# Reordered items of a hand-written schedule: statistics squares, a variance product and edge scaling, 8 cores

**Profiler page.** One profiled execution on the slowest core, in us unless ns is written; L12 is line 12 of the kernel. 1 busy time (PEld: TensorE's weight loads), 2 busy tenths in 40 slices (PEclk: granted clock), 3 DMA queues, 4 the chain that ended last, 5 costly groups with the idle time before them and its releaser, 6 DMA issues.

```text
span 314.2 us, 4064 instructions; the slowest of 8 cores (308.6 to 314.2 us)
## 1 busy us (share of the span) xinstructions
PE 253.0 (81%) x1244; PEld 132.2 (42%) x1244; DVE 224.2 (71%) x448; ACT 184.2 (59%) x324; POOL 90.9 (29%) x139
## 2 busy tenths in 40 slices
PE   0051806998999599995699999999999998999970
PEld 0041803644454245553245554545555553534430
DVE  0878598468999964783796799959676567953334
ACT  2532526427666635477546978976767687745560
POOL 3839293004330011640203441311040402224210
PEclk9999999999999969999979999999999999999997
DMA  7998621047747704434911644675446814675765
GB/s 171 301 321 216 202 79 51 0 177 209 229 149 212 217 8 149 139 90 142 290 37 43 115 157 88 192 166 172 82 95 175 189 32 72 122 140 109 123 100 151
DMA packets 29746, 44.87 MB, mean 143 GB/s; under 512 B 7258, under 2 KB 25912, under 8 KB 29725
## 3 DMA queue, kind: packets, MB, share of 16 engines
q1 hardware_dynamic: 24717, 33.65, 34.4%
q0 software_dynamic: 5008, 10.97, 19.7%
HBM read 13.69 MB, written 19.24 MB: 105 GB/s over the span
## 4 chain that ended last, share of the span: by engine, by line
PE 38%; issue 19%; DVE 14%; DMA 12%; SPq 6%; ACT 6%; POOL 4%; ACTq 0%; POOLq 0%; DVEq 0%
PE ps_md L1450 20%; DMA stg<-in_xP 5%; PE ps_md L1343 4%; PE ps_nums L1343 4%; SPq L606 4%; DMA xin<-in_xP 4%; PE ps_nums L1419 3%; DVE ef L1084 2%; DMA edge<-arena 2%; POOL edge L654 2%; SPq L660 1%; PE ps_nums L1316 1%; PE ps_nums L1349 1%; PE ps_md L1349 1%; ACT x L897 1%
## 5 line engine op out<-in xcount | busy, mean ns | idle before, releaser
L1450 PE MATMUL ps_md<-hl,w 128*128 128x448 f16 (+1 forms) x378 | 80.2, 357 | 2.5 <-DVE w L1179 2.5
L606 POOL DMA_DIRECT2D sh<-hl x84 | 40.5, 491 | 99.5 <-PE ps_md L1450 88.9
L1450 PE MATMUL ps_md<-sh,w 128*128 128x448 f16 (+3 forms) x294 | 64.2, 358 | 4.8 <-ACT x L897 4.6
L1450 PEld LDWEIGHTS ps_md<-hl,w 128*128 128x128 f16 x378 | 37.2, 99 | 38.8 <-DVE w L1179 2.9
L897 ACT ACTIVATE x<-ps_md,yb 128x448 f32<-128x448 f32 x42 | 26.4, 628 | 41.2 <-PE ps_md L1450 25.8
L1450 PEld LDWEIGHTS ps_md<-sh,w 128*128 128x128 f16 (+1 forms) x294 | 28.3, 99 | 37.2 <-ACT x L897 7.1
L1251 DVE TENSOR_TENSOR_SCAN held<-x 128x464 f32<-128x464 f32 x30 | 31.5, 1105 | 0.0
L1343 PE MATMUL ps_md<-held,arena 128*128 128x448 f32 x60 | 26.7, 553 | 2.1 <-ACT arena L940 1.0
L1343 PE MATMUL ps_nums<-held,arena 128*128 128x448 f32 x60 | 26.8, 556 | 0.4 <-DVE held L1292 0.3
L1260 DVE TENSOR_TENSOR_SCAN held<-xq 128x464 f32<-128x464 f32 x21 | 22.0, 1103 | 2.4 <-DMA out_xP<-held 2.3
L755 POOL DMA_DIRECT2D out_xP<-held x10 | 9.3, 928 | 47.0 <-DVE held L1284 24.6
(11 more groups left out here) (189 smaller groups left out, 411.4 us busy)
## 6 DMA issues: line engine op xcount, KB each, us to landing
out_xP<-x SPq DMA_DIRECT2D x13, 696.0 KB, 5.2
out_xP<-held POOLq DMA_DIRECT2D x10, 696.0 KB, 6.6
xin<-in_xP SPq DMA_DIRECT2D x9, 672.0 KB, 6.4
sh<-hl SPq DMA_DIRECT2D x84, 56.0 KB, 2.5
held<-in_xP SPq DMA_DIRECT2D x4, 672.0 KB, 13.8
out_xP<-arena POOLq DMA_DIRECT2D x3, 696.0 KB, 6.4
hl<-stg SPq DMA_DIRECT2D x3, 672.0 KB, 5.2
sh<-hl SPq DMA_DIRECT2D x56, 28.0 KB, 2.5
```

The source lines that it names most:

```text
L606: eng.dma_start(sh[row:row + EACH, SLOT[c], parts, 2:2 + CPX], hl[place:P:SHIFT_PERIOD, tiles, src_parts, a:a + CPX]).then_inc(ready[SLOT[ ...
L1450: last = nc.tensor.matmul(ps_m[m % 2][:, 0:CPX + e], w16[0:k_rows, f, wpart, n * P:(n + 1) * P], rhs, start=(t == 0), stop=(t == len(terms ...
```

**Timings so far.**

| | us |
|---|---|
| median of 3 runs (315.10 to 316.53) | 315.98 |
| the profiled execution | 316.31 |
| its span on the slowest core (core 1) | 314.2 |
| spans of the eight cores | 308.6 to 314.2 |
| TensorE busy | 253.0 (81%) |
| VectorE busy | 224.2 (71%) |
| ScalarE busy | 184.2 (59%) |
| GpSimd busy | 90.9 (29%) |

**Computes.**

```
def _gn(v): 32 groups of channels; mean and variance over (H, W, channels of the group)
# block 0
g   = _gn(x)
xs  = g with each channel shifted vertically by one of (-2,-1,0,1,2,1,0,-1) rows
x_h = xs @ w_h + b_h ;  x_c = g @ w_c + b_c
a   = softmax over 3 of (gelu(mean(2*x_h + x_c) @ w_r1 + b_r1) @ w_r2 + b_r2)
x1  = x + (x_h*(a0+a1) + x_c*a2) @ w_p + b_p
# block 1
y   = _gn(x1)
s   = window sum of 5 along W of y ;      num = window sum of 20 along channels of s*s
d   = window sum of 5 along W of y*y ;    den = (window sum of 20 along channels of d) * norm
out = x1 + num / den
```

**Modification.** Only the order of items changes, and one item is divided in two. In the first image's last chunks `read:6`, `moments0` and `lost` go behind `keep:4.1`; `norm0` and `split:1` behind `project:5.1`; `place:1` behind `project:5.2`; `gate` (with `shift0` and `shift:2`) behind `project:6.1`. On ScalarE `stat:5.1` now stands ahead of the gated weights, `stat:6.1` moves behind `fold:2` and `stat:6.2` behind `fold:3`. `vsum:0` goes behind `fold:4`; `vprod:0` behind `project:0.0`; `rs2:0`, `escale:0` and `edge:0` behind `keep:0.0`, so behind `window:4`; `escale:1`, `project:0.1` and `keep:0.1` come ahead of `energy:4` and `tile:0.0`; `project:0.2` comes ahead of `tile:0.1`. In the last round ScalarE issues the logarithm (`logs`), then `escale:d+1`, then the exponential (`exps`, new); the first `dens` waits for each bank singly and takes the banks in the order 0, 2, 1.

```
-            "read:6 z:3.0 window:3 project:4.0 z:3.1 keep:4.0 z:3.2 moments0 lost project:4.1 keep:4.1 project:4.2 "
+            "z:3.0 window:3 project:4.0 z:3.1 keep:4.0 z:3.2 project:4.1 keep:4.1 read:6 moments0 lost project:4.2 "
             "keep:4.2 ssq:3 store:4",
-            "project:5.0 keep:5.0 norm0 split:1 project:5.1 stat:4.0 stat:4.1 stat:4.2 keep:5.1 place:1 project:5.2 hidden "
+            "project:5.0 keep:5.0 project:5.1 norm0 split:1 stat:4.0 stat:4.1 stat:4.2 keep:5.1 project:5.2 place:1 hidden "
             "keep:5.2 store:5 edges:0 energy:3",
-            "pads0 project:6.0 stat:5.0 keep:6.0 gate shift0 shift:2 project:6.1 keep:6.1 stat:5.1 stat:5.2 "
-            "project:6.2 stat:6.0 stat:6.1 keep:6.2 bias store:6 edges:1",
+            "pads0 project:6.0 stat:5.0 keep:6.0 stat:5.1 project:6.1 gate shift0 shift:2 stat:5.2 keep:6.1 "
+            "stat:6.0 project:6.2 keep:6.2 bias store:6 edges:1",
         )
         ROUND_BOTH = (
-            "staged cols fold:0 stat:6.2 fold:1 fold:2 vsum:0 fold:3 fold:4 vprod:0 rs2:0 escale:0 fold:5 z:4.0 z:4.1 z:4.2 "
-            "edge:0 clear window:4 project:0.0 keep:0.0 energy:4 escale:1 tile:0.0 project:0.1 keep:0.1 edge:1 ssq:4 "
-            "z:5.0 tile:0.1 z:5.1 z:5.2 window:5 project:0.2 keep:0.2 apart1 tile:0.2 ssq:5 edges:2",
+            "staged cols fold:0 fold:1 fold:2 stat:6.1 fold:3 stat:6.2 fold:4 vsum:0 fold:5 z:4.0 z:4.1 z:4.2 clear window:4 "
+            "project:0.0 vprod:0 keep:0.0 rs2:0 escale:0 edge:0 escale:1 project:0.1 keep:0.1 energy:4 "
+            "tile:0.0 edge:1 ssq:4 project:0.2 keep:0.2 apart1 z:5.0 tile:0.1 z:5.1 z:5.2 window:5 tile:0.2 ssq:5 edges:2",
...
-        ) + tuple(f"edges:{d + 2} escale:{d + 1} dens:{d} logs:{d} nums:{d} edge:{d + 1} ratio:{d} " +
+        ) + tuple(f"edges:{d + 2} dens:{d} logs:{d} escale:{d + 1} exps:{d} nums:{d} edge:{d + 1} ratio:{d} " +
...
+                elif what == "exps":
+
+                    r = ratio_all(c)
                     act.wait_ge(s_ln, GM + c - CHUNKS + 1)
                     nc.scalar.activation(r, r, ACT.Exp, scale=-1.0).then_inc(s_rec, 1)
...
-                    pe.wait_ge(s_ln, GM + c - CHUNKS)
-                    for n in range(KT):
-                        own_channels(c, n, 1)
+                        for n, free in ((0, 0), (2, GM - 1), (1, GM)):
+                            wait(pe, s_ln, free)
+                            own_channels(c, n, 1)
+                    else:
+                        pe.wait_ge(s_ln, GM + c - CHUNKS)
+                        for n in range(KT):
+                            own_channels(c, n, 1)
```

**Outcome.** Faster: a run takes 3.4% less time than it did.

| | before | after |
|---|---|---|
| median, same chip (4 runs each) | 316.25 (315.1 to 317.12) | 305.32 (304.65 to 306.3) |
| ratio of the times | | 0.9659 [0.9615, 0.9703] |
| the profiled execution | 316.31 | 304.88 |
| its span on the slowest core | 314.2 (core 1) | 302.7 (core 1) |
| spans of the eight cores | 308.6 to 314.2 | 296.6 to 302.7 |

The kernel is 10.9 us faster by the medians, 11.4 us by the two profiled executions; 12.0 us were forecast. Core 1 is the slowest in both profiles, so its rows can be laid side by side. First the slowest and the fastest core of the kernel after, span and mean granted clock.

What follows compares the result with a forecast made beforehand. TensorE bounds the steady part, with losses to idle time and half clock ahead of it and short waits behind. 9.8 us up to tile:0.0 plus 2.2 in the last round make 12.0: 304.0 us, range 301.8 to 308.0.

Steps and rivals of the forecast that it cites:

- Step 1: At project:4.2, read:6 behind keep:4.1: idle 0.35 us instead of 4.04, full clock, 6.7 us ahead by its end.
- step 2: At norm0, moved behind project:5.1: VectorE's moments end at 115.6, so norm0 starts 3.5 us sooner.
- Step 3: From hidden to the gates: hidden 6.4 us sooner in all, 0.5 given back at the gate, 5.9 us won.
- Steps 4 and 5: In the folds: fewer squares bring ScalarE's fold:0 7.6 us sooner; vprod:0 moved, project:0.0's last three matmuls end 10.5 us sooner.
- Step 6: At tile:0.0: a new 2.4 us wait, rs2:0 being behind window:4; tile and project:0.1 done with 9.8 us won.
- Step 7: The steady part, TensorE bound, keeps its length and moves forward by 9.8 us.
- Step 8: In the last round, logarithm, exponential and ratio come sooner: 2.2 us taken, 4.7 at most.
- The rival of the falling clock: TensorE's clock falls in front of tile:0.0, costing 1.8 to 3 us: 306.4, chance 0.2.
- the signs that the prediction had named for being wrong: Half-clock tile:0.0, VectorE waiting over 1 us for ScalarE in folds, TensorE idle between 160 and 250, last round unchanged.
- The other rivals: Edge copies bind the last round: 306.2, chance 0.15; VectorE or ScalarE holds the folds: 307 to 309, chance 0.1.

Runs made afterwards that it cites:

- experiment 1: The kernel before with only read:6, moments0 and lost moved behind keep:4.1: 315.85 us against 316.37, ratio 0.9988.
- experiment 2: The kernel before with read:6, moments0 and lost behind keep:4.1, and norm0, split:1 and place:1 each one project later: 312.52 us against 317.57, ratio 0.984.
- experiment 8: The kernel after with window:4 moved from behind fold:5 to behind bias: 304.05 us against 317.57, ratio 0.9565; again 302.84 against 316.39, ratio 0.9558.
- Experiment 6: The kernel after with vprod:0 alone put back ahead of fold:5: 308.24 us against 317.57, ratio 0.9712.
- Experiments 8 and 9: The run of experiment 8, and the same with vsum:0 also moved behind fold:5: the latter 302.38 us against 316.39, ratio 0.9541.
- experiment 5: The kernel before with the last round's new order of logs, escale and exps alone, first dens as before: 313.82 us against 316.37, ratio 0.9943.
- experiment 4: The kernel before with the new order of the folds and the second image's start alone, stat:6.1 taken along: 312.46 us against 316.37, ratio 0.9875.

**Why the prediction came out as it did.**

The predicted 304.0 us stands against 305.32 measured, inside the range of 301.8 to 308.0. On core 1, which the sum was made for, 12.0 forecast stands against 11.4.

- **Step 1** held in the trace: 0.25 us of idle for 0.35, full clock, `norm0` at 115.84 for 115.6. By itself it is worth nothing (experiment 1), which the working did not say; it held only together with step 2 (experiment 2).
- **Step 2's 3.5 us** is the gain of core 1, and the mis-sized term for the others. From the end of `project:4.1` to `norm0` the eight cores took 9.4 to 13.0 us before (mean 11.3) and 9.52 to 9.55 after: 1.8 us on the mean of the cores, 3.5 on core 1, nothing on core 3. The prediction let the fast cores' lead in span cover this. But in the kernel after all cores take the same time from there on within 2.5 us, and the slowest is the one whose `project:4.1` ends last: core 1 (106.3) in the first profiled execution, core 0 (107.0) in the second (that of experiment 8), the first ones ending at 101.8 and 102.9. To the last group of TensorE the mean of the cores gained 10.8 us, which is what the medians show (10.9).
- **Step 3**: `hidden` at 119.68 for 119.5, `fold:0` at 132.13 for 131.8.
- **Steps 4 and 5**: ScalarE reached `fold:0` at 136.90 for 137.1; the last three matmuls of `project:0.0` ended at 145.3 for 145.5, their wait 1.00 for 1.5 us. Experiment 6 gives the move of `vprod:0` some 1.7 us of the 10.5.
- **Step 6**: the new wait came as predicted, 2.35 us for 2.4, ended by the edge split, at 150.95 for 151.4: 10.3 us won instead of 9.8. Experiments 8 and 9 confirm its cause: `window:4` out of the chain, and it is 0.24.
- **Step 7 failed**: "keeps its length". It gave back 1.0 us on core 1, 0.72 of it in one wait at 208.63 for a split of edges. VectorE, core 1, of the kernel before and then of the kernel after:

```profile
212.07 3.16 DVE L1260 TENSOR_TENSOR_SCAN held<-xin 128x464 f32<-128x464 f32 x3 [3.42 <-DMA out_xP<-held]
...
216.16 1.20 DVE L1277 TENSOR_TENSOR edge<-edge 64x928 bf16<-64x928 f32 x1
```

```profile
203.11 3.15 DVE L1263 TENSOR_TENSOR_SCAN held<-xin 128x464 f32<-128x464 f32 x3 [3.98 <-DMA out_xP<-held]
...
207.19 1.19 DVE L1280 TENSOR_TENSOR edge<-edge 64x928 bf16<-64x928 f32 x1
```

  The split stands behind an `energy` that waits for the DMA of an output, in both kernels. TensorE was fully busy there before, but the split ended at 217.36 and the tile that needs it started at 218.06: the slack of this chain was 0.70 us, where the prediction had read 9 us of slack from VectorE's share of busy time. TensorE then came 10.3 us sooner and this chain only 9.0, as its DMA was issued 9.5 us sooner (195.85 for 205.37) and landed 7.2 us after its issue instead of 6.7. Cores 1, 3 and 7 have this wait with 0.5 to 0.8 us; the cores that were held up by the low clock at `tile:0.0` (below) came later and have none.
- **Step 8** was sized low for core 1: 2.74 us for 2.2. On the mean of the cores it is right: from the near-channel matmuls of `dens:7` to the last group they take 38.7 us before, 36.2 and 36.6 in the two executions of the kernel after. Alone (experiment 5) it gave 1.8 to 2.55. Of the thirteen groups from `nums:7` to `nums:13` nine took 2.49 us before (released late), in the kernel after two.
- **The end**: 0.65 us more from the last `ratio` to the end of the span, a term the sum did not have. On core 1 the misses of steps 6, 7, 8 and the end are +0.5, -1.0, +0.5 and -0.65 us; that they nearly cancel is luck. So is part of the fit to the medians, since the sum of core 1 holds 1.7 us in step 2 that the mean of the cores did not have.
- **The rival of the falling clock** happened, though not on core 1. With the idle time of step 7, that makes two of the signs that the prediction had named for being wrong. TensorE's timeline on core 0 and on core 4 of the kernel after:

```profile
148.07 1.83 PE L1346 MATMUL ps_md<-held,arena 128*128 128x448 f32 x2 [2.35 <-DVE edge L1280]
...
151.62 1.50 PE L1453 MATMUL ps_md<-sh,w 128*128 128x450 f16 x7
```

```profile
147.19 1.34 PE L1346 MATMUL ps_md<-held,arena 128*128 128x448 f32 x2 [2.35 <-DVE edge L1280]
...
150.57 1.77 PE L1453 MATMUL ps_md<-sh,w 128*128 128x450 f16 x7
```

The tile takes 3.4 to 3.6 us there (start to start) instead of 2.00. Cores 0, 4 and 6 show it in this execution (core 5 in part of the project behind), cores 3, 4 and 6 in the second (cores 1 and 7 in part), behind the same two waits (1.00 and 2.35 us) as the cores that stay at 2.4 GHz. The price at the tile was near the 1.8 us of the prediction: core 0 starts its next project 3.55 us behind the start of the tile, core 1 2.00. But not all of it is left behind the steady part: the cores with the fall reach `dens:7` 145.1 to 145.5 us behind their `project:4.1`, those without 144.0 to 144.6, since the former run without the wait of 0.72 us. So it costs 0.9 us by the means, and not on the slowest core of either execution. In experiments 8 and 9, with 0.24 us in front of the tile, no core fell. With five of eight cores in the kernel after on that chip, that is an estimated 0.6 of the 1.6 us left open there (5/8 of 0.9); the rest stays open.

The Trainium skill, "TensorE: Matmul & The Clock Gate", section "What's actually happening", says that an idle stretch halves the clock. The trace agrees only in part. The same wait lets the clock fall on some cores and not on others: 3.05 us on six of eight (experiment 1), 3.40 us on seven of eight (experiment 6), 2.35 us at the tile on three of eight in full, and on none of the six that have it in experiment 4.

The prediction had read the fall before from core 1 alone. There a wait of 3.18 us before `vprod:0` left the clock up, and it fell at `tile:0.0`; the line of `fold:5` between them:

```profile
148.68 1.62 PE L1419 MATMUL ps_nums<-arena,xin 128*128 128x384 f16 x9
```

Only core 0 was like it. On the other six cores of the kernel before the clock fell right behind that wait (3.17 to 3.21 us), at `fold:5` and `project:0.0`, and their `tile:0.0` ran at full clock. So waits of 2.46 and 0.57 us went with a fall at the tile on two cores only, and on the other six the half clock that the change took away was the one behind the wait for `vprod:0`. Those six also waited 1.4 us for VectorE's mean of block 1 (L1203) some 16 us behind `tile:0.0`, a wait that no core has in the kernel after.
- **The other rivals** did not come: the edge copies leave the round 2.7 us shorter, and no engine holds the folds.

Not tried: the singled waits of the first `dens` by themselves. By the trace they bring nothing: the group of `dens:7` loses its wait of 1.05 us, and its near-channel matmuls at 254.30 wait 0.93 us for `edge:7` instead.

**What to carry to other kernels.**

In a schedule of in-order engines, a wait removed can come back at the next item that is due by another engine, as it did here; look up when that item is released, and put enough ready work in front of it. Size a gain on every core and take the mean of them when, as here, which core is the slowest changes from one execution to the next. Where a new wait appears in front of a tile, read what the chain that ends it holds and take its longest item, if it needs nothing of the chain, to a place where that engine is idle: here 3 us for one moved scan, 1.3 of them at the tile itself.

**What the runs showed that was not expected.**

A fully busy stretch is no proof that nothing stands close behind: a chain with 0.70 us of slack, moved less than TensorE was, put 0.7 us of waits in it. And a GpSimd memset of 2.34 us holds whichever of VectorE's variance or band steps falls beside it (2.78 us for 0.68), but not every operation of VectorE: in the kernel after it ran from 141.13 to 143.47, and VectorE went on working beside it. One row of that time:

```profile
141.86 0.62 DVE L1182 SCALAR_TENSOR_TENSOR w<-ps_md,rsw,w 128x384 f16<-128x384 f32 x1 [0.65 <-ACT w L866]
```

This multiplication, which reads PSUM, took the 0.62 us that it takes elsewhere, and the small sums behind it (from 142.40 to 142.96) kept their 0.16 to 0.17 us each.
